# A fused block of cross-attention, self-attention and a feed-forward layer: the same steps in another order on all five queues

## The chip, the cores and the metric

The kernel runs on the 8 cores of one Trainium2 chip. The batch of 64 sequences is divided by batch, 8 to a core; the cores exchange nothing. The metric is the device time in microseconds of the slowest core.

## The reference, cut to what matters

```python
x = x + xattn(ctx_1024, layernorm(x), mask)     # x [64,64,256], ctx [64,256,256]
x = x + attn(layernorm(x))
x = x + ffn(layernorm(x))

def xattn(src, dst, mask):                      # 16 heads of 16
    q, k, v = dst @ Wq.T, src @ Wk.T, src @ Wv.T
    scores = q k^T + rel_bias[:, bucket(j - i)]
    scores = where(mask, scores, -1e9)
    return (softmax(scores) @ v) @ Wo.T

def attn(x):                                    # 16 heads of 64, 2 null keys, causal, alibi
    xn = layernorm(x) * g + b
    q, (k, v) = xn @ Wq, x @ Wkv                # null keys and values put in front
    sim = 8 * l2norm(q) * q_scale @ (l2norm(k) * k_scale)^T + alibi
    return softmax(causal(sim)) @ v @ Wout

def ffn(h):                                     # 8 experts, rank 16, top 2
    s = softmax(h @ gate_w.T + gate_b); top = top_k(s, 2); val = sum of the two
    for the two chosen experts e:
        out += val * (relu(h @ wi.T + bi + (h @ A[e].T) @ B[e].T) @ wo.T + bo)
```

## The kernel before

A core works on 4 units (`u` = 0 to 3) of 2 sequences, 128 rows of x each. A unit passes three phases, and units overlap: while unit 1 is in its x phase, unit 0 is in its a phase, and so on. The phases are cut into steps with names; a token such as `x_scores.1.3` is the step `x_scores` of unit 1 with the number 3.

The **x phase** is the cross-attention. `load`, `load_ctx` fetch x with the mask, and the context. `x_split_ctx` splits the context into a high and a low float16 part (ScalarE the high one, GpSimd the low one, a tensor-tensor over 128x1024); every product of float32 matrices is made of three float16 matmuls (`mm3`). `x_k`, `x_v`, `x_q` are the projections, after them come copies on ScalarE (`x_copy_k`, `x_spread_q`) and the low parts on VectorE (`x_split_k`, `x_spread_q`). q and k then go out to HBM (`stack_q_out`, `stack_k_out`) and back in another layout into `qst` and `kst` (`stack_q_in`, `stack_k_in`); `stack_mask` writes the mask rows of `kst`. There are 16 score tiles a unit, in 8 pairs: `x_scores` (pair, TensorE, bank `ps_s`), `x_bias` (tile, VectorE: adds the relative bias from `bias`, keeps the maximum), `x_exp` (tile, ScalarE), `x_turn_probs` (pair, TensorE, `ps_t`), `x_copy_probs` (pair, ScalarE), `x_pv` (TensorE, four times a unit). `x_invert`, `x_turn_inv`, `x_copy_inv`, `x_split_inv`, `x_spread_inv`, `x_copy_weights`, `x_weigh`, `x_merge`, `x_out`, `x_residual` finish the unit. The first scores of the next unit reuse `ps_s` and wait for `x_split_inv` and for that unit's stacks.

The bias table is made once: `setup_table` (TensorE, then a copy by VectorE), `store_table` writes it to HBM in 32 copies (640 KB), and `gather_bias` reads four shifted pieces back, waiting for the store to land. Unit 0's first `x_bias` waits for the gather.

The **a phase** is the self-attention: two layer norms (`a_stats`, `a_rstd` on GpSimd, `a_norm` on VectorE; results `a_x` and `a_n`), `a_turn`, `a_k`, `a_q`, `a_v`, lengths of the heads (`a_lengths` on VectorE, `a_length` on GpSimd, `a_unit` on VectorE), `a_turn_kq`, `a_place_keys`, `a_spread`, `a_scores`, `a_bias`, `a_softmax_top`, `a_exp`, `a_softmax_end`, `a_turn_probs`, the null keys (`a_scale_nulls` on GpSimd, `a_turn_nulls`), `a_pv`, `a_out`, `a_residual`. The **f phase** is the feed-forward layer: `f_norm`, `f_turn`, `f_z`, `f_logits`, `f_exp`, `f_route` (13 small operations of VectorE), `f_turn_z`, `f_first`, `f_relu`, `f_second`, `f_split_hid`, `f_y`, `f_final`, `store`.

Twelve weights are fetched by `piece.0` to `piece.11` and split into high and low parts by `split_hi` and `split_lo` (ScalarE and VectorE for 0 to 8, GpSimd in three steps for 9 to 11). `piece.4` is a_wq, 5 a_wk (it lands in the place of `f_wo`), 6 a_wv, 7 a_wo, each 1 MB; 8 is f_zw, 9 f_wi, 10 f_loraB, 11 f_wo. `setup_consts` issues fifteen small loads, alibi last. The null values need `null_values_hi`/`_lo`, `null_project` and `null_projected` (`nv`). `warm_up` and `keep_warm` are matmuls whose result nobody reads (four of 128x512 in each `keep_warm`); `keep_warm.0` waits for the last unit's `a_copy_v`.

What sets the order is the table `ORDER` alone: one string for each of SyncE (the transfer queue), TensorE, ScalarE, VectorE and GpSimd. Each engine's program walks its own string and calls the step's function, which first waits for the semaphores that its data need. The engines run their strings strictly in order, so a step that waits holds all that stand behind it:

```python
        def order(engine):

            return [(step, [int(n) for n in at_unit]) for step, *at_unit in
                    (token.split(".") for token in ORDER[engine].split())]
...
            for step, args in order("dve"):
                steps[step](*args)
```

## Time and profile before

| | |
|---|---|
| timed runs | 264.51, 266.77, 278.86 us, median 266.77 |
| profiled execution, slowest core (its span; the page gives no other time of it) | 265.3 us |
| other cores | 260.6 to 265.2 us |
| TensorE busy | 203.3 us (77%) |
| VectorE busy | 180.6 us (68%) |
| ScalarE busy | 151.5 us (57%) |
| GpSimd busy | 91.9 us (35%) |
| mean TensorE clock granted | 0.929 of full speed |
| transfers | 23.55 MB, 17322 packets |

The span runs from the first to the last instruction of a core. Busy shares are averages over stretches with different limits. In a timeline each row is one instruction or several merged (x2), and the brackets behind it give the idle time of that engine just before and the work that ended it. A row of the table of stretches has start and end, the length, the busy time of TensorE's matmuls, its weight loads, VectorE, ScalarE and GpSimd with their instructions in brackets, the granted clock, the share of time in which the DMA engines are busy, and GB/s.

### The profile page before, as it was taken

To read this page: it belongs to the slowest core of one execution; us is meant where nothing else is said; L and a number is where in the kernel's file an instruction comes from. 1 tells how busy PE (TensorE), PEld (TensorE's weight loads), DVE (VectorE), ACT (ScalarE), POOL (GpSimd) and SP (SyncE) were. 2 spreads that over 40 slices of the span, in tenths; PEclk is the share of its full clock that TensorE was granted. 3 is DMA by queue.
4 is the path that set the end of the run, shared out by engine and by line. 5 is a ranking of instruction groups with operands and counts; after the bars stand their busy time and mean duration, and the time that the engine had idled before them with its cause. 6 is when DMAs were issued, how large, how long until landed. Compare 5 with 4: busy or idle time off the path is not lost.

```text
span 265.3 us, 5645 instructions; the slowest of 8 cores (260.6 to 265.3 us)
## 1 busy us (share of the span) xinstructions
PE 203.3 (77%) x2201; PEld 141.2 (53%) x2201; DVE 180.6 (68%) x459; ACT 151.5 (57%) x368; POOL 91.9 (35%) x104
## 2 busy tenths in 40 slices
PE   0790342877578984848999989899899799989794
PEld 0260211655345553626577768666676574678383
DVE  0544452388388879898858979859999768745523
ACT  3444221899466994439977759768848526251120
POOL 5520420009937798436510001248024910101000
PEclk9997595679857999979999999999999999999999
DMA  5993999995670100640002540000000000000000
GB/s 165 215 302 66 241 208 337 265 337 165 185 245 1 42 0 22 170 130 5 0 2 69 151 121 4 2 21 0 2 2 0 2 21 2 2 2 0 20 2 20
DMA packets 17322, 23.55 MB, mean 89 GB/s; under 512 B 2152, under 2 KB 13840, under 8 KB 17296
## 3 DMA queue, kind: packets, MB, share of 16 engines
q1 hardware_dynamic: 17296, 23.20, 31.2%
q8 instruction: 17, 0.28, 0.4%
q14 instruction: 9, 0.07, 0.1%
HBM read 17.82 MB, written 4.33 MB: 83 GB/s over the span
## 4 chain that ended last, share of the span: by engine, by line
PE 31%; DVE 26%; ACT 12%; SPq 8%; issue 8%; DMA 7%; POOL 6%; DVEq 0%; ACTq 0%; POOLq 0%
SPq L483 5%; POOL a_len L1654 3%; PE ps_t L697 3%; DMA kst<-k_hbm 3%; DVE S L1313 3%; ACT S L1039 3%; PE ps_f L569 3%; DMA q_hbm<-qT 2%; PE ps_f L571 2%; PE ps_f L570 2%; PE ps_p L569 2%; PE ps_p L570 2%; PE ps_p L571 2%; PE ps_s L683 2%; DMA mask<-in_mask 2%
## 5 line engine op out<-in xcount | busy, mean ns | idle before, releaser
L1039 ACT ACTIVATE S<-S,x_nmx 128x256 f32<-128x256 f32 x64 | 32.2, 506 | 13.4 <-DVE x_nmx L1313 12.9
L1313 DVE CUSTOM_DVE_ANT_0 S<-ps_s,bias 128x256 f32<-128x256 f32 x64 | 24.9, 419 | 20.3 <-PE ps_s L683 15.0
L1654 POOL TENSOR_TENSOR a_len<-a_len,half 128x8 f32<-128x8 f32 x16 | 29.3, 1831 | 1.3
L683 PE MATMUL ps_s<-kst,qst 128*128 128x256 f16 x64 | 14.4, 313 | 16.2 <-DMA kst<-k_hbm 6.9
L697 PE MATMUL ps_t<-ident,S 128*128 128x128 f32 x128 | 22.7, 307 | 2.9 <-ACT pT L1055 2.5
L1055 ACT ACTIVATE pT<-ps_t 128x512 f32<-128x512 f32 x32 | 19.0, 594 | 3.9 <-PE ps_t L697 3.8
L697 PEld LDWEIGHTS ps_t<-ident,S 128*128 128x128 f32 x128 | 16.6, 158 | 6.9 <-issue 3.1
L1660 POOL TENSOR_TENSOR aN<-aS,a_sum 128x128 f32<-128x128 f32 x4 | 3.8, 938 | 41.6 <-DVE a_sum L1433 41.6
L683 PEld LDWEIGHTS ps_s<-kst,qst 128*128 128x128 f16 x64 | 5.9, 107 | 21.4 <-issue 12.6
L1397 DVE TENSOR_TENSOR a_raw<-a_raw,a_len 128x512 f32<-128x512 f32 x16 | 12.9, 808 | 3.6 <-POOL a_len L1654 3.4
L592 PE MATMUL ps_o<-wq 128*128 128x512 f16 x56 | 13.2, 379 | 0.7 <-ACT stage L1124 0.7
L1390 DVE TENSOR_REDUCE a_len<-a_work 128x8 f32<-128x512 f32 x16 | 10.9, 681 | 2.4 <-ACT a_work L1110 2.3
L1039 ACT ACTIVATION_READ_ACCUMULATOR S<-S,x_nmx 128x1 f32 x64 | 12.4, 193 | 0.0
L569 PE MATMUL ps_f<-zT,f_loraB 128*128 128x128 f16 x56 | 11.2, 220 | 0.9 <-ACT f_h L1176 0.7
L715 PE MATMUL ps_o<-pT,v 128*32 128x128 f32 x256 | 11.1, 296 | 0.3 <-ACT pT L1055 0.3
L570 PE MATMUL ps_f<-zT,f_loraB 128*128 128x128 f16 x56 | 11.2, 219 | 0.0
L571 PE MATMUL ps_f<-zT,f_loraB 128*128 128x128 f16 x56 | 11.2, 219 | 0.0
L570 PE MATMUL ps_f<-fT,f_wi 128*128 128x128 f16 x56 | 10.8, 219 | 0.0
L571 PE MATMUL ps_f<-fT,f_wi 128*128 128x128 f16 x56 | 10.8, 219 | 0.0
L569 PE MATMUL ps_f<-fT,f_wi 128*128 128x128 f16 x56 | 10.8, 219 | 0.0
L569 PE MATMUL ps_p<-xnT,wq 128*128 128x128 f16 x12 | 2.7, 249 | 10.6 <-DVE xnT L1277 10.6
L1602 POOL TENSOR_SCALAR f_wi<-stage 128x1024 f16<-128x1024 f32 x2 | 2.3, 1144 | 24.4 <-DMA stage<-in_f_wiT 24.4
(317 smaller groups left out, 697.8 us busy)
## 6 DMA issues: line engine op xcount, KB each, us to landing
ctxT<-in_ctxT SPq DMA_DIRECT2D x4, 512.0 KB, 7.3
k_hbm<-kT SPq DMA_DIRECT2D x4, 512.0 KB, 5.7
kst<-k_hbm SPq DMA_DIRECT2D x4, 512.0 KB, 6.4
kst<-negm SPq DMA_DIRECT2D x4, 256.0 KB, 3.6
a_work<-in_a_wq SPq DMA_DIRECT2D x1, 1024.0 KB, 8.8
q_hbm<-qT SPq DMA_DIRECT2D x8, 128.0 KB, 4.2
bias<-table SPq DMA_DIRECT2D x4, 256.0 KB, 8.6
qst<-q_hbm SPq DMA_DIRECT2D x4, 256.0 KB, 4.5
```

The costliest lines, as they stand in the source:

```text
L483: sp.dma_start(dst, src).then_inc(sem["consts"], 16)
L569: mm(to, left(0), right(0), start=start, stop=False, **flags)
L570: mm(to, left(0), right(1), start=False, stop=False, **flags)
L571: return mm(to, left(1), right(0), start=False, stop=stop, **flags)
L592: mm(ps_o[:], wq[:, 0, 0, 0:P], wq[:].rearrange("p k c n -> p (k c n)")[:, 0:512], start=True, stop=True)
L683: last = mm(ps_s[:, t % 2 * TK:(t % 2 + 1) * TK], qst[:, pair, b, :], kst[:, pair, b, :], start=True, stop=True)
L697: last = turn(ps_t[:, (t % 2 * 2 + c) * P:(t % 2 * 2 + c + 1) * P], S[:, t % S_BUFS, c * P:(c + 1) * P], ident[:])
L1039: go(S[:, t % S_BUFS, :], S[:, t % S_BUFS, :], ACT.Exp, bias=x_nmx[:, t:t + 1], scale=-1.0, accum_out=x_sum[:, t:t + 1]).then_inc(sem["exp ...
L1055: go(pT[:, first:first + 2].rearrange("p t c m -> p (t c m)"), ps_t[:], ACT.Copy)\
L1313: nc.vector.tensor_tensor_reduce(out=S[:, t % S_BUFS, :], in0=ps_s[:, t % 2 * TK:(t % 2 + 1) * TK], in1=bias[:, pair, :], scale=-1.0, scal ...
L1397: tt(a_raw[:, which, heads], a_raw[:, which, heads], a_len[:, which, heads].unsqueeze(2).broadcast_to([P, 8, AD]), ALU.mult)\
L1654: tt(ln, ln, half[:, 0:8], ALU.pow).then_inc(sem["a_len"], 1)
```

## The change

Only the five strings of `ORDER` differ. Each holds the same tokens as before, in another order; no function, wait, buffer or shape is changed. A line of TensorE's string, and GpSimd's first:

```diff
     pe="""
-    setup_table x_k.0.0 x_turn.0 x_k.0.1 warm_up x_q.0 x_v.0.0 x_v.0.1 x_turn.1 x_q.1 x_k.1.0 null_turn x_k.1.1
+    x_k.0.0 setup_table x_turn.0 x_k.0.1 warm_up x_v.0.0 x_v.0.1 x_q.0 x_k.1.0 x_scores.0.0 x_turn.1 x_q.1
...
     pool="""
-    setup x_mask.0 x_split_ctx.0 x_rstd.0 x_mask.1 x_rstd.1 setup_nulls_a x_split_ctx.1 setup_nulls_b split_hi.9.0
+    x_split_ctx.0 setup x_rstd.0 x_mask.0 setup_nulls_a x_mask.1 x_split_ctx.1 x_rstd.1 setup_nulls_b
```

The file is six lines longer, so each line number is 6 higher in the changed kernel (L1313 is L1319).

**The transfer queue before unit 0's first scores.** The queue of SyncE from the last constant (alibi) on. Before:

```order
L483 DMA alibi<-in_c_alibi 128x1056
L460 DMA q_hbm<-qT 128x2x256 x2
L450 DMA k_hbm<-kT 128x4x512
L545 DMA bias<-table 32x8x256 x4
L440 DMA qst<-q_hbm 64x2x1024
L440 DMA qst<-q_hbm 32x2x1024
L440 DMA kst<-k_hbm 32x2x2048
L440 DMA kst<-k_hbm 64x2x2048
```

In the changed kernel (`x_ld` and `mask` with them are unit 1's, `ctxT` unit 1's context, `kst<-negm` the mask rows):

```order
L489 DMA alibi<-in_c_alibi 128x1056
L420 DMA x_ld<-in_x 128x256
L424 DMA mask<-in_mask 32x128
L456 DMA k_hbm<-kT 128x4x512
L431 DMA ctxT<-in_ctxT 128x1024
L446 DMA kst<-k_hbm 32x2x2048
L446 DMA kst<-k_hbm 64x2x2048
L466 DMA q_hbm<-qT 128x2x256 x2
L440 DMA kst<-negm 32x8x512
L521 DMA table<-hT 512x1x320
L446 DMA qst<-q_hbm 64x2x1024
L446 DMA qst<-q_hbm 32x2x1024
L551 DMA bias<-table 32x8x256 x4
```

k's way out now comes first, and its way back before q goes out; the mask rows and the store of the table, which stood ahead of the constants, now stand between q's way out and its way back, and the gather of the bias comes last. Not in these rows: a_wk (`f_wo<-in_a_wkv`) moved from behind this piece to ahead of `x_ld` of unit 0, and the loads of unit 2's context, f_zw and f_loraB moved behind unit 1's stacks.

**From unit 0's last tiles to unit 1's first, VectorE.** Two `ISA` rows are one `x_bias`; `nv` is `null_projected`. Before:

```order
L1313 ISA S,x_nmx<-ps_s,bias 128x256
L1313 ISA x_nmx 128x1
L1251 SCALAR_TENSOR_TENSOR f_zw<-f_h,f_zw 128x272
L1324 RECIPROCAL x_inv<-x_sum 128x2x16
L1331 SCALAR_TENSOR_TENSOR x_invT<-ps_s,x_invT 64x128
L1244 SCALAR_TENSOR_TENSOR nv<-ps_a,nv 32x256 x2
L1313 ISA S,x_nmx<-ps_s,bias 128x256
L1313 ISA x_nmx 128x1
```

In the changed kernel:

```order
L1319 ISA S,x_nmx<-ps_s,bias 128x256
L1319 ISA x_nmx 128x1
L1330 RECIPROCAL x_inv<-x_sum 128x2x16
L1337 SCALAR_TENSOR_TENSOR x_invT<-ps_s,x_invT 64x128
L1319 ISA S,x_nmx<-ps_s,bias 128x256
L1319 ISA x_nmx 128x1
L1319 ISA S,x_nmx<-ps_s,bias 128x256
L1319 ISA x_nmx 128x1
L1346 TENSOR_TENSOR o_all<-ps_o,o_all 128x512
```

The split of f_zw and the null rows have left the place between the two units; both now stand just ahead of unit 1's fifteenth tile. The split of a_wk, which stood after unit 0's eighth tile, now stands ahead of the first, and unit 1's `x_spread_q` and `x_split_k`, which stood ahead of the first tile, stand among unit 0's tiles.

**GpSimd at unit 0's two layer norms.** `a_rs` are the two operations of `a_rstd`; VectorE's `a_norm` waits for the second. Before:

```order
L1621 TENSOR_SCALAR a_rs<-a_mv 128x1
L1623 TENSOR_TENSOR a_rs<-a_rs,half 128x1
L1616 TENSOR_TENSOR f_loraB<-aS,f_loraB 128x1024
L1621 TENSOR_SCALAR a_rs<-a_mv 128x1
L1623 TENSOR_TENSOR a_rs<-a_rs,half 128x1
```

In the changed kernel:

```order
L1608 TENSOR_SCALAR f_loraB<-aS 128x1024
L1615 TENSOR_SCALAR aS<-aS 128x1024
L1622 TENSOR_TENSOR f_loraB<-aS,f_loraB 128x1024
L1627 TENSOR_SCALAR a_rs<-a_mv 128x1
L1629 TENSOR_TENSOR a_rs<-a_rs,half 128x1
L1627 TENSOR_SCALAR a_rs<-a_mv 128x1
L1629 TENSOR_TENSOR a_rs<-a_rs,half 128x1
L1627 TENSOR_SCALAR x_rs<-x_mv 128x1
L1629 TENSOR_TENSOR x_rs<-x_rs,half 128x1
```

The remainder of f_loraB, which stood between the two norms' steps, now stands ahead of both; unit 2's statistics and context remainder follow them directly. In the same way the context remainder of unit 3, which stood directly behind unit 1's second `a_rstd`, now stands behind unit 1's second `a_length`.

In the tail, `keep_warm.0` stood behind the last unit's first `a_scores` and `keep_warm.1` to `.6` behind its second; now `.0`, `.1` and `.2` stand ahead of the first, and `f_first.2.0` and `f_second.2.0` have moved ahead of `a_turn_probs.3.0`. `f_logits.2` and `f_route.2` of VectorE moved ahead of `a_bias.3.0`.

## Rows read from the trace of the kernel before

**Rows 1.** The page: busy engines, and the bandwidth in 40 slices of 6.63 us.

```profile
PE 203.3 (77%) x2201; PEld 141.2 (53%) x2201; DVE 180.6 (68%) x459; ACT 151.5 (57%) x368; POOL 91.9 (35%) x104
...
GB/s 165 215 302 66 241 208 337 265 337 165 185 245 1 42 0 22 170 130 5 0 2 69 151 121 4 2 21 0 2 2 0 2 21 2 2 2 0 20 2 20
```

**Rows 2.** Busy time in five stretches of the span, slowest core.

```profile
0.00:44.30 44.30, 17.92 (x91) 8.75 (x91) 16.64 (x29) 14.69 (x25) 13.69 (x21) 0.85 0.83 211
44.30:71.30 27.00, 18.46 (x151) 13.41 (x152) 16.54 (x40) 20.57 (x49) 11.72 (x7) 0.81 0.82 261
71.30:122.00 50.70, 38.86 (x351) 24.54 (x347) 43.16 (x93) 33.22 (x86) 31.82 (x34) 0.87 0.29 82
122.00:193.30 71.30, 65.19 (x833) 48.39 (x833) 57.83 (x184) 56.84 (x154) 20.84 (x25) 1.00 0.12 35
193.30:265.30 72.00, 62.87 (x786) 46.11 (x783) 46.41 (x115) 26.19 (x56) 13.82 (x18) 1.00 0.02 7
```

**Rows 3.** Timeline of the transfer queue (SPq): start, length, line, transfer.

```profile
15.72 3.41 SPq L483 DMA_DIRECT2D f_gb<-in_f_gb  x1
...
24.80 0.94 SPq L460 DMA_DIRECT2D q_hbm<-qT  x2
...
26.32 2.90 SPq L545 DMA_DIRECT2D bias<-table  x4
31.74 3.21 SPq L440 DMA_DIRECT2D qst<-q_hbm  x2
```

**Rows 4.** Transfers: issues, KB each, median us to landing.

```profile
bias<-table SPq DMA_DIRECT2D x4, 256.0 KB, 8.6
...
f_wo<-in_a_wkv SPq DMA_DIRECT2D x1, 1024.0 KB, 8.9
...
table<-hT SPq DMA_DIRECT2D x1, 640.0 KB, 11.6
```

**Rows 5.** Timeline of VectorE from 44 to 72 us; idle before in brackets.

```profile
44.34 0.42 DVE L1313 CUSTOM_DVE_ANT_0 S<-ps_s,bias 128x256 f32<-128x256 f32 x1 [6.24 <-PE ps_s L683]
...
52.11 2.29 DVE L1251 SCALAR_TENSOR_TENSOR a_wk<-f_wo,a_wk 128x2048 f16<-128x2048 f32 x1
...
62.78 0.41 DVE L1313 CUSTOM_DVE_ANT_0 S<-ps_s,bias 128x256 f32<-128x256 f32 x1
...
63.84 2.10 DVE L1251 SCALAR_TENSOR_TENSOR f_zw<-f_h,f_zw 128x272 f16<-128x272 f32 x1 [0.64 <-ACT f_zw L997]
...
67.26 0.88 DVE L1244 SCALAR_TENSOR_TENSOR nv<-ps_a,nv 32x256 f16<-32x256 f32 x2
71.33 0.42 DVE L1313 CUSTOM_DVE_ANT_0 S<-ps_s,bias 128x256 f32<-128x256 f32 x1 [3.19 <-PE ps_s L683]
```

**Rows 6.** Timeline of VectorE before 44 us: unit 1's q.

```profile
34.36 0.86 DVE L1293 SCALAR_TENSOR_TENSOR qT<-ps_p,qT 64x256 f16<-64x256 f32 x2
```

**Rows 7.** The page: groups of ScalarE (busy, mean ns).

```profile
L1039 ACT ACTIVATE S<-S,x_nmx 128x256 f32<-128x256 f32 x64 | 32.2, 506 | 13.4 <-DVE x_nmx L1313 12.9
...
L1055 ACT ACTIVATE pT<-ps_t 128x512 f32<-128x512 f32 x32 | 19.0, 594 | 3.9 <-PE ps_t L697 3.8
```

**Rows 8.** Timeline of VectorE: three layer norms of the same shape.

```profile
79.32 2.22 DVE L1261 TENSOR_SCALAR a_x<-x,a_mv,a_rs 128x256 f32<-128x256 f32 x1
...
84.15 0.43 DVE L1261 TENSOR_SCALAR a_n<-a_x,a_mv,a_rs 128x256 f32<-128x256 f32 x1
...
113.21 2.20 DVE L1261 TENSOR_SCALAR a_n<-a_x,a_mv,a_rs 128x256 f32<-128x256 f32 x1 [0.45 <-POOL a_rs L1623]
```

**Rows 9.** Timeline of GpSimd at the first of them.

```profile
79.26 2.12 POOL L1616 TENSOR_TENSOR f_loraB<-aS,f_loraB 128x1024 f16<-128x1024 f32 x1
```

**Rows 10.** Timeline of TensorE in the tail: a_scores, fillers, turned probabilities.

```profile
218.39 0.70 PE L842 MATMUL ps_a<-akT,aqT 64*64 64x66 f32 x32
...
223.37 4.48 PE L592 MATMUL ps_o<-wq 128*128 128x512 f16 x20
...
229.12 0.66 PE L853 MATMUL ps_a<-ident,aqT 128*128 128x128 f32 x4 [0.19 <-DVE aqT L1436]
```

208 lines of the change are left out of this document (107 added, 101 removed).

## Prediction

> **What bounds the kernel now.** I read the busy shares first, then cut the span at the points where the arithmetic of a new unit begins, then read the idle time in front of single instructions there. TensorE is busy 77% of the span and nothing else comes near [rows 1], but the table of stretches [rows 2] shows five different regimes. Up to 44.3 us TensorE works 17.9 us and VectorE 16.6 us: this is the transfer queue's stretch (DMA 83% busy, 211 GB/s). From 44.3 to 71.3 us (unit 0's sixteen score tiles and the step into unit 1) no engine is full: VectorE 16.5 of 27.0 us, ScalarE 20.6. From 71.3 to 122.0 us VectorE works 43.2 of 50.7 us (85%). From 122.0 to 193.3 us TensorE works 65.2 of 71.3 us (91%). After that TensorE is busy 62.9 of 72.0 us, but part of that is filler matmuls, and what ends last is the chain of the last unit. So an earlier start is worth its full length only if the later stretches don't need more time for what they are handed.
>
> The sum is made against the span of 265.3 us of the slowest core [rows 2]; the page gives that execution no other time of its own. The median of the three timed runs, 266.77 us, is 1.5 us above it, and I carry the change in microseconds over to the median.
>
> **Part 1: the transfer queue before the first tile.** In the old order SyncE issues fifteen small constant loads ahead of unit 0's q, one of which (f_gb, at 15.72) holds the queue 3.41 us; q goes out only at 24.80, the bias gather at 26.32, and q is asked back at 31.74 [rows 3]. The fifth slice of the bandwidth line (26.5 to 33.2) moves 241 GB/s and the fourth (19.9 to 26.5) only 66, where the five others of the first six stand at 165, 215, 302, 241 and 208, 226 on average [rows 1]. There the engines were starved by the issue of small loads. 44.3 us at 211 GB/s are 9.35 MB; by the order, some 0.95 MB of it are weights queued behind the last thing that the scores need, so 8.4 MB had to move. The new order puts the 1 MB of a_wk [rows 4] in front of the constants, so 9.45 MB must move, but the megabyte lies in the queue while the constants are issued, and fills the hole. If the rate is then the 226 GB/s of the other slices, the last of it lands at 9.45 / 0.226 = 41.8 us, and with some 0.5 us to the first bias operation that is 42.3, against 44.34 [rows 5]. **Term: -2.0 us.** Lower bound: 9.45 MB at the 261 GB/s of the second stretch [rows 2] plus the 2 us before the first bytes come, 38.2, which the queue's waits for its own landings won't allow; I take 40.5 as the early end (-3.8). The late end is the rival below.
>
> On VectorE and TensorE this start stays covered: in the old order VectorE stood idle 6.24 us before 44.34 [rows 5]. Into this hole goes the second half of the a_wk split (2.29 us, same group); unit 1's q and k leave it.
>
> **Part 2: unit 0 and the step into unit 1.** VectorE's first bias operation of unit 1 starts at 71.33 after 3.19 us idle, which the scores matmul ended, 27.0 us after unit 0's first and 8.1 us after unit 0's last has ended (62.78 and 0.41) [rows 5]. The stack of q and k for unit 1 was behind 4 MB of weights and the context of unit 2. The new queue has moved a_wk to the front and unit 2's context, f_zw and f_loraB behind this stack: 1.5 to 2 MB less in front of it, at 261 GB/s 6 to 7 us, so the transfer no longer is the last. What is last then is the arithmetic from unit 0's last bias on: one exp and one copy of turned probabilities, 0.51 and 0.59 [rows 7], and about six smaller steps (reciprocal, two turns, the copy of the inverse and its rest, the spreading, the scores) that I take at 0.3 to 0.6 each, in between these two rows and the shortest rows of the timeline; in all some 4.2 us, where before it took 8.1. Gain 3.9. Against it the tiles themselves: the a_wk split (2.29) leaves the loop, but unit 1's q and k rests enter (0.86 for q [rows 6], two for k that I take as as long together, the small constant steps, estimated at as much as q): some 1.3 us more on VectorE. Sum **-2.6 us**. Between 0 (the stack is still last) and -4.
>
> **Part 3: 71.3 to 122.0 us.** VectorE is 85% full here, so what it is given costs time. It is given the f_zw split (2.10) and the two null rows (0.88) [rows 5] that used to hide in the 8.1 us of part 2, and is rid of unit 3's statistics, 0.6: **+2.35 us**. Second, two operations of this stretch take five times their normal length: the layer norm a_x at 79.32 took 2.22 us and a_n at 113.21 took 2.20, while the same shape takes 0.43 at 84.15 [rows 8]. Beside the first GpSimd runs a tensor-tensor of 2.12 us from 79.26 [rows 9], beside the second the context remainder of the same length. In the new order GpSimd finishes that remainder of f_loraB before the two small steps that these norms wait for, and has moved unit 3's context behind the nulls, so neither pair can start together. At most 3.6 us come back; at least none, if the moved operation meets another one. I take half, **-1.8 us**, since five other long GpSimd operations stay in this stretch and two of them change their partners.
> The Trainium skill ("SBUF — State Buffer", Who interferes with whom) says that VectorE and GpSimd share one pair of ports as an exclusive lock, and that an operation in a two-port mode blocks fully rather than sharing. The 2.22 us beside a 2.12 us operation fit this. By that rule the move gives the whole 3.6 us back where the new neighbour reads PSUM, and nothing where it has two SBUF inputs; the sum would be 1.8 us lower or higher.
> Unit 2's q and k are also computed earlier on TensorE (before the last turned probabilities of unit 1 instead of after), but its scores stand behind a_k and the nulls of unit 0 in both orders, so I count nothing, -3.5 as the end (half the 7.5 us in which VectorE idles here), +3 if VectorE stands for unit 2's x, which it now asks for ten operations earlier.
>
> **Part 4: 122.0 to 193.3 us.** The same steps, but for one each way, lie in this stretch in both orders. TensorE idles 6 us in it. I find no transfer that turns late: k of unit 3 now waits behind its q, but 11 us of TensorE work stand in front of the scores that need it. **0**, ends -3 and +4.
>
> **Part 5: the tail.** Three of the fillers, which take 4.48 us for five groups, 0.9 each [rows 10], now stand before the last unit's first a_scores, together with the z step and the last a_v; TensorE is full there, so a_scores starts some 2.5 us later against the end of the x part. From a_scores (218.39) to the turned probabilities (229.12) the old order needs 10.7 us [rows 10], because the routing of unit 2, 3.3 us of VectorE, lay inside the softmax. It now lies before it: 8.9, -1.8. And one f_first and f_second of unit 2 take the fillers' place inside that wait rather than following it: -1.35. Sum **-0.65 us**, ends -3 and +2.
>
> **Sum.** -2.0 - 2.6 + 2.35 - 1.8 + 0 - 0.65 = -4.7 us: 260.6 us of span, 262.1 us on the median, 1.8% faster. 2% of 266.77 us is 5.3 us, about what a measurement of this kernel can tell from no change.
>
> **Rivals.**
> *A, faster:* the full 3.6 us of the norms come back (1.8 more) and VectorE's idle time between 71.3 and 122 halves (3.5 more), because unit 2 arrives early. That is -10.0 in all, 256.8 us on the median; with either half alone it is 259 to 260. For it speaks that 7.5 us of idle in short gaps is what an order can remove; against it that every step there has its turn on four engines.
> *B, no change:* the earlier start is real but is spent: unit 1 starts 4.6 us earlier and VectorE, or a later wait for a transfer, makes it up by 122 us. 266.5 us. For it: the stretches behind are 85 and 91% full.
> *C, slower:* the store of the bias table. The old order issued it ahead of the constants and had it long when the gather needed it; it took 11.6 us to land [rows 4]. Now it stands behind the read of k, which waits for k's own landing, behind q and the mask, so it is issued at about 27.5 to 28.5 (an estimate: q's low part is ready near 26, since x of unit 0 now comes behind 2.7 MB, 12 us at 226 GB/s, and the a_wq and a_wk splits stand ahead of q on ScalarE; the four issues behind it take 0.5 each), and the gather waits for it. If it again takes 11.6 us, the gather is issued from 40.1 to 43.0 (2.90 us [rows 3]) and lands 8.6 us later [rows 4]: first bias operation at 51.6, +7.3 instead of -2.0, in all -4.7 + 9.3 = +4.6 us, 271.4 us. It decides from a first bias operation at 47.0 on; before that the kernel still is faster. Against it: 11.6 us was with some 2 MB queued ahead, now it is 1.3 MB.
>
> **Chances.** Forecast 0.40 (259 to 265), A 0.25, B 0.17, C 0.18. Faster by over 2% (under 261.4): A and a third of the forecast, 0.39. Slower by over 2%: under half of C, 0.08. The rest, 0.53, within. The range takes in A down to 256.5 and C up to 270.5.
>
> **What the profile after would show.** The first bias operation at 40.5 to 44; f_gb or its neighbours holding the queue 3 us or more while a_wk loads, and no slice near 66 GB/s before 40 us; the scores of unit 1 starting without a transfer as the last thing waited for, near 66.5 us; a_x and a_n norms near 0.43 us; the first x bias of unit 2 near 117; 9 us from the last a_scores to its turned probabilities. I am wrong if the bias gather ends the wait for the first tile after 47 us, if the total idle time of VectorE from 71 us on grows by more than 4 us, or if the last unit's a_scores starts more than 28 us after x_out.

## The result: 2.2% slower

The changed kernel takes 271.33 us (median of 5 runs, 271.09 to 274.31), the kernel before 266.94 us beside it; the ratio of their times is 1.022, with a 95% interval of 1.015 to 1.029. The forecast was 262.1 us, with a range up to 270.5. The ratios, here and below, leave out the executions in which the cores of one die ran at a lower granted clock and the whole took longer; the medians keep them (old_queue_new_engines below has 278.07, its undisturbed runs 269.28 and 271.09).

The page of the changed kernel: busy times, the bandwidth in 40 slices of 6.77 us, and the chain that ended last, by engine.

```profile
PE 205.7 (76%) x2201; PEld 141.1 (52%) x2201; DVE 169.6 (63%) x459; ACT 150.3 (56%) x368; POOL 91.3 (34%) x104
...
GB/s 160 199 278 135 253 140 172 238 263 116 79 176 215 154 25 40 45 209 140 4 2 1 138 186 9 4 4 19 2 2 0 2 0 23 2 2 0 19 2 19
...
PE 41%; DVE 19%; DMA 15%; ACT 10%; issue 5%; POOL 5%; SPq 3%; DVEq 0%; ACTq 0%; POOLq 0%
```

VectorE works 11 us less than in [rows 1], and the kernel is slower. The hole of 66 GB/s has been replaced by 135, 140 and 172 in three of the slices before 50 us. The table of stretches, cut at the same events as [rows 2] (first x_bias of unit 0, 1 and 2, last unit's x_out; slowest core, which is core 0 now):

```profile
0.00:56.10 56.10, 17.86 (x84) 8.72 (x84) 15.21 (x20) 14.41 (x19) 11.39 (x18) 0.81 0.85 197
56.10:85.00 28.90, 21.02 (x166) 14.14 (x167) 14.93 (x46) 19.71 (x52) 11.57 (x9) 0.72 0.58 169
85.00:130.90 45.90, 38.64 (x338) 24.18 (x337) 34.65 (x95) 33.88 (x88) 28.86 (x30) 0.89 0.36 101
130.90:199.40 68.50, 65.11 (x834) 48.17 (x833) 58.09 (x185) 55.41 (x152) 25.12 (x30) 1.00 0.12 36
199.40:270.80 71.40, 63.08 (x787) 45.87 (x783) 46.70 (x115) 26.92 (x59) 14.37 (x18) 0.99 0.02 7
```

Against [rows 2] the stretches changed by +11.8, +1.9, -4.8, -2.8 and -0.6 us. So 13.7 us are lost before unit 1's first tile and 8.2 are won behind it: two results that nearly cancel, both larger than any term of the prediction.

**The start.** The transfer queue (start, length, line, transfer), which answers to [rows 3]; the last three rows are unit 1's. A transfer has an issue, the time that the queue spends on it, and a landing, the time from its issue until its data are there:

```profile
5.02 0.43 SPq L502 DMA_DIRECT2D f_wo<-in_a_wkv  x1
5.49 0.47 SPq L420 DMA_DIRECT2D x_ld<-in_x  x1
...
25.66 0.38 SPq L456 DMA_DIRECT2D k_hbm<-kT  x1
...
28.86 1.06 SPq L446 DMA_DIRECT2D kst<-k_hbm  x2
32.20 1.26 SPq L466 DMA_DIRECT2D q_hbm<-qT  x2
33.50 0.67 SPq L440 DMA_DIRECT2D kst<-negm  x1
34.22 0.61 SPq L521 DMA_DIRECT2D table<-hT  x1
35.39 5.08 SPq L446 DMA_DIRECT2D qst<-q_hbm  x2
43.35 1.80 SPq L551 DMA_DIRECT2D bias<-table  x4
...
75.03 1.23 SPq L446 DMA_DIRECT2D qst<-q_hbm  x2
76.35 1.02 SPq L446 DMA_DIRECT2D kst<-k_hbm  x2
77.46 0.62 SPq L440 DMA_DIRECT2D kst<-negm  x1
```

VectorE over the same time; each bracket is idle time and what ended it. The rows are x_stats of unit 0, the copy that makes the bias table ready for its store, the low part of q, unit 1's x_norm and x_split_turned, and the first x_bias, which answers to the first of [rows 5]:

```profile
17.78 0.43 DVE L1261 BATCH_NORM_STATS2 x_st<-x_ld 128x6 f32<-128x256 f32 x1 [6.29 <-DMA x_ld<-in_x]
...
18.35 0.45 DVE L1219 COPY hT<-ps_s 16x320 f32<-16x320 f32 x1
...
32.21 0.86 DVE L1299 SCALAR_TENSOR_TENSOR qT<-ps_f,qT 64x256 f16<-64x256 f32 x2 [4.49 <-ACT qT L1039]
...
40.64 0.41 DVE L1267 TENSOR_SCALAR x_n<-x_ld,x_mv,x_rs 128x256 f32<-128x256 f32 x1 [5.25 <-POOL x_rs L1629]
...
46.66 0.42 DVE L1283 TENSOR_TENSOR xnT<-ps_p,xnT 128x256 f16<-128x256 f32 x1 [3.41 <-ACT xnT L1018]
...
56.13 0.42 DVE L1319 CUSTOM_DVE_ANT_0 S<-ps_s,bias 128x256 f32<-128x256 f32 x1 [7.92 <-DMA bias<-table]
```

The chain of waits names three transfers on the way to that first tile, and one on the way to unit 1's (start, length):

```profile
5.49 12.27 DMA x_ld<-in_x
...
34.22 9.12 DMA table<-hT
44.70 11.41 DMA bias<-table
...
77.46 7.08 DMA kst<-negm
```

x of unit 0 lands 12.3 us after its issue, behind the megabyte of a_wk. Its q is ready only at 33.1, where the kernel before had it at 23.1: in the new strings v stands ahead of q on TensorE, and the high part of a_wk ahead of it on ScalarE (1.90 us from 29.62). The table's store has had its data since 18.8, but it stands behind q and the mask rows in the queue and goes out at 34.2. The read of k, asked for when k has landed, was issued by 29.9 and held nothing more up here. The gather waits for the store's landing, and its last part lands 11.4 us after its issue. That is rival C's mechanism, 4.5 us worse than rival C had it: the first tile starts at 56.1, not 51.6. On all eight cores the gather is what the first tile waits for.

**The cores differ.** Of the changed kernel's cores the fastest and the slowest (span, clock), and below it the first x_bias of the fastest, core 2:

```profile
core 0: 270.8 us, clock 0.910
...
core 2: 259.5 us, clock 0.919
```

```profile
45.76 0.43 DVE L1319 CUSTOM_DVE_ANT_0 S<-ps_s,bias 128x256 f32<-128x256 f32 x1 [2.25 <-DMA bias<-table]
```

The first tile starts between 45.8 and 56.1 us on the eight cores (in the kernel before between 41.6 and 44.6), and a core that starts 10.4 us later ends 11.3 us later. From unit 1's first x_bias to VectorE's last operation it is 182 to 186 us on all eight; before it was 191 to 193. So a late start isn't made up, and the later part is faster for every core, whenever it starts.

**The norms and the tail.** Unit 0 to 3's norms (count, min/median/max of a duration in ns), for [rows 8]:

```profile
L1267 DVE TENSOR_SCALAR a_x<-x,a_mv,a_rs x4: 380/404/411, 92.2 to 201.4; 128x256 f32<-128x256 f32 x4
...
L1267 DVE TENSOR_SCALAR a_n<-a_x,a_mv,a_rs x4: 405/410/415, 94.9 to 203.5; 128x256 f32<-128x256 f32 x4
```

And TensorE at the last unit's first a_scores and its turned probabilities, for [rows 10]:

```profile
228.27 0.70 PE L848 MATMUL ps_a<-akT,aqT 64*64 64x66 f32 x32
...
236.21 0.62 PE L859 MATMUL ps_a<-ident,aqT 128*128 128x128 f32 x4
```

### The profile page after: what moved, and what is told of

It reads as the page before. It is cut to its first block, busy times and chain, and to the rows that moved or that the text cites. A ratio compares the mean times of both kernels' runs of the same rounds, so it can differ in the third digit from the quotient of the medians.

```text
span 270.8 us, 5645 instructions; the slowest of 8 cores (259.5 to 270.8 us)
## 1 busy us (share of the span) xinstructions
PE 205.7 (76%) x2201; PEld 141.1 (52%) x2201; DVE 169.6 (63%) x459; ACT 150.3 (56%) x368; POOL 91.3 (34%) x104
## 4 chain that ended last, share of the span: by engine, by line
PE 41%; DVE 19%; DMA 15%; ACT 10%; issue 5%; POOL 5%; SPq 3%; DVEq 0%; ACTq 0%; POOLq 0%
DMA x_ld<-in_x 5%; DMA bias<-table 4%; PE ps_p L575 4%; PE ps_p L576 3%; PE ps_p L577 3%; DMA table<-hT 3%; PE ps_t L703 3%; DVE S L1319 3%; PE ps_f L575 3%; PE ps_f L577 3%; PE ps_f L576 3%; DMA kst<-negm 3%; ACT S L1045 2%; PE ps_o L598 2%; POOL a_len L1660 2%
## 5 line engine op out<-in xcount | busy, mean ns | idle before, releaser
L1319 DVE CUSTOM_DVE_ANT_0 S<-ps_s,bias 128x256 f32<-128x256 f32 x64 | 25.5, 420 | 20.5 <-DMA bias<-table 7.9
L1660 POOL TENSOR_TENSOR a_len<-a_len,half 128x8 f32<-128x8 f32 x16 | 28.0, 1752 | 1.3
L689 PE MATMUL ps_s<-kst,qst 128*128 128x256 f16 x64 | 13.7, 299 | 18.3 <-DVE x_nmx L1319 14.0
L575 PE MATMUL ps_p<-ctxS,wk 128*128 128x512 f16 x16 | 8.1, 504 | 21.6 <-DVE wk L1257 11.6
L689 PEld LDWEIGHTS ps_s<-kst,qst 128*128 128x128 f16 x64 | 5.9, 104 | 23.1 <-DVE x_nmx L1319 15.7
L575 PEld LDWEIGHTS ps_p<-ctxS,wk 128*128 128x128 f16 x16 | 1.9, 118 | 23.9 <-DVE wk L1257 11.6
L598 PE MATMUL ps_o<-wq 128*128 128x512 f16 x56 | 13.9, 380 | 0.0
L1396 DVE TENSOR_REDUCE a_len<-a_work 128x8 f32<-128x512 f32 x16 | 10.7, 679 | 2.5 <-ACT a_work L1116 2.5
L1638 POOL TENSOR_TENSOR ctxS<-ctxT,ctxS 128x1024 f16<-128x1024 f32 x4 | 8.5, 2125 | 8.8 <-ACT ctxS L1012 8.8
L1403 DVE TENSOR_TENSOR a_raw<-a_raw,a_len 128x512 f32<-128x512 f32 x16 | 10.7, 677 | 0.8 <-POOL a_len L1660 0.8
L577 PE MATMUL ps_f<-fT,f_wi 128*128 128x128 f16 x56 | 10.8, 219 | 0.0
L576 PE MATMUL ps_f<-fT,f_wi 128*128 128x128 f16 x56 | 10.8, 219 | 0.0
## 6 DMA issues: line engine op xcount, KB each, us to landing
a_work<-in_a_wq SPq DMA_DIRECT2D x1, 1024.0 KB, 13.7
```

What stands on the lines that cost most here:

```text
L575: mm(to, left(0), right(0), start=start, stop=False, **flags)
L576: mm(to, left(0), right(1), start=False, stop=False, **flags)
L577: return mm(to, left(1), right(0), start=False, stop=stop, **flags)
L598: mm(ps_o[:], wq[:, 0, 0, 0:P], wq[:].rearrange("p k c n -> p (k c n)")[:, 0:512], start=True, stop=True)
L689: last = mm(ps_s[:, t % 2 * TK:(t % 2 + 1) * TK], qst[:, pair, b, :], kst[:, pair, b, :], start=True, stop=True)
L1319: nc.vector.tensor_tensor_reduce(out=S[:, t % S_BUFS, :], in0=ps_s[:, t % 2 * TK:(t % 2 + 1) * TK], in1=bias[:, pair, :], scale=-1.0, scal ...
```

## The experiments

All are orders of the same tokens. "Old" is the order of the kernel before, "changed" that of the kernel after. Ratios are to the kernel before on the same chip; a point is 1% of its time (2.7 us). The first tile is the range of the first x_bias over the eight cores of the profiled execution.

| kernel | median us | ratio, 95% interval | first tile us |
|---|---|---|---|
| x_first | 271.83 | 1.014 (1.006 to 1.021) | 48.0 to 53.7 |
| table_early | 272.90 | 1.017 (1.008 to 1.026) | 47.5 to 54.9 |
| both_early | 273.31 | 1.019 (1.009 to 1.030) | 46.7 to 56.0 |
| mask_too | 273.29 | 1.019 (1.013 to 1.024) | 48.7 to 56.1 |
| queue_mended | 270.26 | 1.009 (1.005 to 1.013) | 48.2 to 53.1 |
| old_start_new_rest | 260.21 | 0.971 (0.964 to 0.979) | 40.9 to 45.2 |
| new_queue_old_engines | 269.95 | 1.011 (1.007 to 1.014) | 47.9 to 54.6 |
| old_queue_new_engines | 278.07 | 1.011 (1.004 to 1.017) | 49.2 to 53.3 |
| gpsimd_start | 265.81 | 0.997 (0.993 to 1.000) | 46.4 to 50.7 |
| mask_first_new_engines | 269.24 | 1.007 (1.003 to 1.012) | 46.4 to 49.7 |
| late_table | 262.80 | 0.980 (0.975 to 0.986) | 43.4 to 47.2 |
| old_two_norms | 265.90 | 0.993 (0.990 to 0.997) | 39.6 to 44.1 |
| gpsimd_rest | 269.36 | 1.010 (1.006 to 1.015) | 40.9 to 44.1 |
| new_from_unit_2 | 269.44 | 1.005 (1.001 to 1.009) | 41.9 to 44.4 |
| seam_mended | 263.60 | 0.986 (0.981 to 0.991) | 40.5 to 44.3 |
| constants_behind | 262.50 | 0.981 (0.977 to 0.986) | 41.5 to 47.3 |
| ways_back_first | 260.96 | 0.976 (0.971 to 0.981) | 40.9 to 45.7 |

### Single moves in the changed queue

**x_first**

```diff
-piece.3 piece.0 load_ctx.0 piece.1 piece.2 load_ident load_rel piece.5 load.0 piece.4
+piece.3 piece.0 load_ctx.0 load.0 piece.1 piece.2 load_ident load_rel piece.5 piece.4
```

> The changed kernel with one token of SyncE's string moved: x and the mask of unit 0 (load.0) go out third and fourth after the first two weights and the context, instead of tenth behind the 1 MB of a_wk. Theory 1 (x came late, at 17.8 us, VectorE in order held the k and q parts behind it, and every transfer from k's way out on was late): k goes out near 20 instead of 25.7 us, q near 25 instead of 32.2, the gather some 7 us earlier, first x_bias of the slowest core near 48 instead of 53 to 56, time 271.3 - 7 = 264.3 us. Theory 2 (the table's store behind q is what costs, and x matters little): q is not what the gather waits for, the store still goes out behind the mask rows; less than 3 us come back, 268.5 us or more.

**table_early**

```diff
-setup_consts load.1 stack_k_out.0 load_ctx.1 stack_k_in.0 stack_q_out.0 stack_mask.0 store_table
+setup_consts load.1 store_table stack_k_out.0 load_ctx.1 stack_k_in.0 stack_q_out.0 stack_mask.0
```

> The changed kernel with one token of SyncE's string moved: the store of the bias table goes out right behind unit 1's x, near 20.5 to 21 us instead of 34.2, while x of unit 0 still stands behind a_wk. Theory 2: the gather is no longer held by the landing of the table (it was issued at 43.4, 2.9 us after q's way back); it goes out at 40.5 or a little earlier, first x_bias 3 to 5 us earlier, 267 us. Theory 1: the queue is still late from k's way out on (25.7 us), so at most those 3 us come back, and most of the 9 us stay: 268 to 270 us.

**both_early** has both moves.

> The changed kernel with both moves: x of unit 0 ahead of the third weight, and the table's store behind unit 1's x. If the two causes add up, the first x_bias of the slowest core comes near 44 to 45 us and the whole delay of 9 us comes back: 262 us. If one hides the other (the queue waits for either alone anyway), it is no better than the better of the two single moves, 264 to 265 us.

None brought the start back. Against the changed kernel's 1.022 the ratios fell by 0.3 to 0.9 points, which is within the intervals. x_first came out as theory 2 had it (less than 3 us back), but table_early, where theory 2 wanted 3 to 5 us back, gave less still, and the two together gave no more. x_first shows why. Its queue, slowest core:

```profile
21.96 0.38 SPq L452 DMA_DIRECT2D k_hbm<-kT  x1
...
28.32 1.06 SPq L442 DMA_DIRECT2D kst<-k_hbm  x2
29.42 1.10 SPq L462 DMA_DIRECT2D q_hbm<-qT  x2
...
35.40 4.46 SPq L442 DMA_DIRECT2D qst<-q_hbm  x2
41.04 1.80 SPq L547 DMA_DIRECT2D bias<-table  x4
```

k goes out 3.7 us earlier and takes longer to land, q goes out 2.8 us earlier and is asked back at the same time. In both_early the slowest core sent k at 22.77, behind the 640 KB of the table's store, and asked for it at 33.34; there this read did hold q, which was ready at 29.9 and went out at 34.4. What is taken out of one wait is found in the landing of the next. GpSimd held a second chain, in x_first too:

```profile
36.72 0.61 POOL L1643 TENSOR_SCALAR negm<-mask 32x512 f16<-32x512 uint8 x1 [11.03 <-DMA kst<-negm]
```

It waits for the landing of unit 0's mask rows, and unit 1's x_norm, which VectorE has in front of the first tile, waits for it.

**mask_too** adds stack_mask.0 behind store_table to both_early; **queue_mended** moves the gather and q's way out ahead of k's way back as well:

```diff
-load.1 store_table stack_k_out.0 load_ctx.1 stack_k_in.0 stack_q_out.0 stack_mask.0 stack_q_in.0 gather_bias
+load.1 store_table stack_mask.0 stack_k_out.0 load_ctx.1 gather_bias stack_q_out.0 stack_k_in.0 stack_q_in.0
```

> The kernel both_early with the mask rows of unit 0 sent right behind the table's store as well, k's way back still ahead of q's way out. Theory (in both_early GpSimd waited at x_mask for the landing of the mask rows, near 36.7 us and later, and VectorE's x_norm of unit 1, ahead of the first tile, for GpSimd: 9 to 12 us idle): this wait goes, and the cores that started at 46.5 to 47.5 us start 2 to 3 us earlier; the cores whose first tile waits for the gather (52 to 56 us) stay, since the gather is still behind k's landing and q's: time 270 us or more. Rival (the mask held everything): all cores near 45, 263 us.

> The changed kernel with the queue's first part mended and all four engines' strings as changed: x of unit 0 third, the table's store and the mask rows right behind unit 1's x (near 20 to 22 us), then k's way out, the context, the gather of the bias, q's way out, and only then k's way back and q's way back. Theory (the order of the queue alone made the start late: stores behind a read that waits for its own landing): the gather is out before 34 us, the slowest core's first x_bias near 43 to 45, time 261 to 263 us. Rival (the engines' own new order holds it: q's low part is ready only at 29.6 us in the profiles with x early, where the old queue sent q at 24.8, and VectorE has the a_wk split and unit 1's norm ahead of the first tile): q is back near 40, first x_bias at 47 or later, 265 us or more.

mask_too came out as expected for the time (270 us or more), but no core started earlier: 48.7 us at the earliest, 46.7 in both_early. queue_mended gives 1.3 points of the 2.2 back, in time and start as the rival had it. On the slowest core the queue, and VectorE's low part of q:

```profile
31.97 2.63 SPq L547 DMA_DIRECT2D bias<-table  x4
34.65 1.95 SPq L462 DMA_DIRECT2D q_hbm<-qT  x2
```

```profile
29.59 0.86 DVE L1295 SCALAR_TENSOR_TENSOR qT<-ps_f,qT 64x256 f16<-64x256 f32 x2 [4.29 <-ACT qT L1035]
```

The rival's cause is part of it. q is ready at 30.5, late by the engines as it said, and then stands another 4.2 us behind the queue's own wait for the table's landing and the gather's issue. Its way back is asked for at 43.6, and VectorE stood at x_split_turned of unit 1 until 51.6, behind TensorE's x_scores.0.0, which waits for q.

### The change in two halves

**old_start_new_rest**: old up to the first tile of unit 1 (SyncE up to unit 1's stacks, GpSimd up to a_rstd.0.0), changed behind. Against the changed strings, the start is the old one; against the old strings, SyncE's seam reads:

```diff
-stack_q_in.1 stack_k_in.1 piece.10 load_ctx.3 piece.11 load.2 stack_mask.2 stack_q_out.2 load.3 stack_k_out.2
+stack_q_in.1 stack_k_in.1 piece.10 load.2 piece.11 stack_mask.2 stack_q_out.2 load_ctx.3 stack_k_out.2
```

> All five strings: the old order up to unit 1's first score tile (SyncE up to unit 1's stacks, GpSimd up to unit 0's first a_rstd), the changed order for everything behind. Theory: the changed order is worth 7 to 8 us from unit 1's first x_bias on, whatever the start (in the trace of the changed kernel the stretch from there to the end takes 184 us on the cores that start at 73 us and on those that start at 85, against 192 in the old): 266.9 - 7.5 = 259.4 us. Rival (slack: the later stretches only made up for a late start, and an early start is not handed on): 265 to 267 us.

2.9% faster than the kernel before, 5% faster than the changed kernel. Its stretches, cut as above (slowest core, 257.3 us):

```profile
0.00:45.20 45.20, 17.93 (x91) 8.78 (x91) 17.02 (x29) 14.61 (x25) 14.95 (x21) 0.84 0.86 215
45.20:71.40 26.20, 20.01 (x169) 13.95 (x169) 15.87 (x41) 21.07 (x50) 12.03 (x7) 0.76 0.80 256
71.40:117.50 46.10, 38.26 (x326) 23.92 (x327) 33.37 (x91) 33.06 (x85) 26.35 (x30) 0.85 0.32 90
117.50:185.90 68.40, 65.18 (x835) 48.18 (x834) 58.07 (x186) 55.63 (x152) 26.05 (x30) 1.00 0.12 37
185.90:257.30 71.40, 63.07 (x786) 45.82 (x783) 46.69 (x115) 26.98 (x59) 14.35 (x18) 1.00 0.02 7
```

Unit 1 starts at the same time as in [rows 2], and the last three stretches take the same 46, 68.5 and 71.4 us as in the changed kernel: the gain is the later order's own, and not slack. No version that I tried was faster. In two places the seam isn't clean: unit 2's context remainder on GpSimd and VectorE's f_zw split and null rows stay at their old places, in the stretch before.

### Which part of the start

**new_queue_old_engines**: old_start_new_rest with the changed SyncE string up to load_pick, the mask rows behind load.1. **old_queue_new_engines**: the changed kernel with the old SyncE string up to unit 1's stacks, and

```diff
-act: x_copy_v.0.1 split_hi.5 x_spread_q.0      dve: x_norm.1 split_lo.5 x_split_turned.1
+act: x_exp.0.4 split_hi.5 x_copy_probs.0.1     dve: x_bias.0.7 split_lo.5 x_bias.0.8
```

> The kernel old_start_new_rest (260.2 us) with SyncE's string as changed up to load_pick, but the mask rows right behind unit 1's x (in the changed place the old engines' order would wait in a circle); TensorE, ScalarE, VectorE and GpSimd start in the old order. Theory (the queue makes most of the 11 us between 260.2 and 271.3): x of unit 0 lands at 16 to 18 us again, VectorE, which asks for it first, stands there, the table's store goes out behind q, first x_bias of the slowest core at 52 or later, 268 us or more. Rival (the engines' new order makes most of it): first x_bias at 47 or earlier, under 264 us.

> The changed kernel with SyncE's string in the old order up to unit 1's stacks, and only the split of a_wk moved back on ScalarE and VectorE to behind unit 0's fifth exp and eighth bias tile (in the changed place it would wait for a load behind the q that waits for it); everything else on the four engines as changed. Theory (the queue makes most): the first x_bias comes at 43 to 47 us, at most 3 us later than with the old engines, because TensorE computes v ahead of q, and the time is 261 to 263 us. Rival (the engines' order makes most): q goes out near 29 instead of 20 to 25 us, first x_bias at 48 or later, 266 us or more.

Each run bears out the theory that its own half makes most of the loss, so as rivals both fail: each half alone costs 4.0 points and the two together 5.1 (1.011 and 1.011 against 0.971 with neither and 1.022 with both). The halves overlap instead of adding up. My reading is that the start is one chain through five in-order strings, and a string that doesn't fit the others holds it. Two displaced steps show how.

**gpsimd_start**: old_start_new_rest with

```diff
-pool: setup x_mask.0 x_split_ctx.0 x_rstd.0 x_mask.1 x_rstd.1
+pool: x_split_ctx.0 setup x_rstd.0 x_mask.0 x_mask.1 x_rstd.1
```

> old_start_new_rest with GpSimd's first steps alone in the changed order: context remainder of unit 0, memsets, x_rstd, and only then the mask rows, which the old order made second. Theory (the queue stands at the mask rows, from 5.1 to about 13.7 us as in the run with the old queue and the new engines): the constants, q and the gather all go out 7 to 8 us later, first x_bias of the slowest core at 50 or later, 266 to 268 us: this one displaced step is as dear as the whole change of the engines. Rival (the load hole behind it takes it up, since the bytes in front have landed anyway): first x_bias at 47 or earlier, under 263.5 us.

2.6 points, between the two expectations. The queue of its slowest core (load_ident, the mask rows, q's way out):

```profile
5.02 0.47 SPq L507 DMA_DIRECT2D ident<-in_c_ident  x1
12.66 0.76 SPq L435 DMA_DIRECT2D kst<-negm  x1
...
30.10 0.94 SPq L461 DMA_DIRECT2D q_hbm<-qT  x2
```

SyncE stands 7.2 us, to 12.66, for mask rows that GpSimd makes at 12.03 and that the scores need only after 40 us (in old_start_new_rest they went out at 6.88), and q goes out 5.3 us later than in [rows 3]. The Trainium skill ("DMA: Bandwidth & Descriptors", Anatomy of one DMA — SWDGE (gpsimd) path) says that any semaphore wait of a DMA happens on the issuing sequencer before dispatch; the rows agree, and show the price of that here.

**mask_first_new_engines**: old_queue_new_engines with `setup x_mask.0 x_split_ctx.0 x_rstd.0 setup_nulls_a x_mask.1` first on GpSimd.

> old_queue_new_engines with GpSimd's first steps back in the old order (memsets, mask rows of unit 0, context remainder, x_rstd; then null keys, mask of unit 1), TensorE, ScalarE and VectorE as changed. Theory (the mask rows were the dear step): the queue goes past them at 6 to 7 us, q, gather and ways back as in the old kernel, first x_bias of the slowest core at 45 to 47, 262 to 263 us. Rival (v ahead of q on TensorE and ScalarE, and q behind k, cost as much again): q out near 29, first x_bias at 49 or later, 266 us or more.

The rival again: the mask rows go out at 6.6 us, but only 0.4 points come back, within the intervals. On core 3 SyncE now stands at the table's store until 13.7 us (10.1 on this core of the old kernel); TensorE's string has x_k.0.0 ahead of setup_table. q goes out at 27.6, not near 29. TensorE's first scores are there at 47.3, and VectorE, which has unit 1's x_split_turned ahead of the first tile, starts it 2.4 us later:

```profile
48.20 0.42 DVE L1279 TENSOR_TENSOR xnT<-ps_p,xnT 128x256 f16<-128x256 f32 x1 [11.27 <-ACT xnT L1014]
48.54 1.22 DVE L1230 TENSOR_TENSOR hT<-f_n,hT 128x1024 f16<-128x1024 f32 x1
49.67 0.42 DVE L1315 CUSTOM_DVE_ANT_0 S<-ps_s,bias 128x256 f32<-128x256 f32 x1
```

**late_table**, rival C alone: old_start_new_rest with

```diff
-load_ctx.1 store_table setup_consts stack_q_out.0 stack_k_out.0 gather_bias
+load_ctx.1 setup_consts stack_q_out.0 stack_k_out.0 store_table gather_bias
```

> The kernel old_start_new_rest with one token of SyncE's string moved: the store of the bias table from ahead of the fifteen constants (10.3 us) to behind k's way out (near 26.5 us), just ahead of the gather, which waits for it. This is the prediction's slower rival alone, on a start that is otherwise the old one. By the rival the landing takes 9 to 11.6 us, the gather goes out at 36 to 38 instead of 26.3, everything behind it (q's and k's way back) too, and the first x_bias comes near 50 instead of 41 to 45: 260.2 + 6.5 = 267 us. Against it: with the queue otherwise empty at 26 us the store lands in 4 to 5 us and the transfers behind it were not bound by the gather's issue; less than 3 us, 263 us.

0.9 points or 2.5 us, not 6.5. On the slowest core the store went out at 22.9 and the gather at 32.0, a landing of 9.1 us as the rival had it; but the constants were out 5 us earlier without the store in front of them, and the first tile waited for k's way back, not for the gather. So on the old start the table's place costs about a quarter of the 11 us between the two kernels that differ in the start alone (260.2 and 271.3). That isn't its share in the changed kernel, as the parts don't add up: putting the store back early there (table_early) gave 0.5 points, within the intervals.

### Which part of the gain behind it

**old_two_norms**: the kernel before with

```diff
-pool: split_scale.10.0 a_rstd.0.0 split_lo.10.0 a_rstd.0.1        x_split_ctx.3 a_scale_nulls.0 a_length.1.0.0 a_length.1.0.1
+pool: split_scale.10.0 split_lo.10.0 a_rstd.0.0 a_rstd.0.1        a_scale_nulls.0 a_length.1.0.0 a_length.1.0.1 x_split_ctx.3
```

> The kernel before with two tokens of GpSimd's string moved, nothing else: the remainder of f_loraB ahead of unit 0's first a_rstd, unit 3's context remainder behind unit 1's second a_length. By the prediction's term a_x at 79 us and a_n at 113 us fall from 2.2 us to 0.43, 3.6 us of VectorE, and if the stretch is bound by VectorE the time falls by that: 267.5 - 3.6 = 263.9 us. Rival (VectorE's time isn't what the stretch ends by, or the moved operations meet others): the norms are short, but the time falls by less than 1.5 us.

-1.8 us (0.7%, outside the noise), half of the 3.6. The stretches say where the other half went. From unit 1's first tile to unit 2's the eight cores take 46.4 us in the mean, where they took 50.0 in the kernel before: the whole 3.6. From there to unit 3's they take 37.2 where they took 35.0. On the slowest core the norms of the prediction fell to 0.41 us each; unit 0's a_n took 0.98, and unit 3's x_norm at 120 us, which now met the moved context remainder, 2.23. So the prediction's term was right for its stretch, and what follows gave half of it back.

**gpsimd_rest**: the kernel before with the changed GpSimd string from a_rstd.0.0 on (f_rstd.0 and f_rstd.1 stay at their old places).

```diff
-pool: ... split_scale.11.0 a_length.0.0.0 ... split_lo.11.0 split_hi.11.1 split_scale.11.1 split_lo.11.1 a_rstd.1.0
+pool: ... a_length.0.0.0 ... split_scale.11.0 split_lo.11.0 a_rstd.1.0 a_rstd.1.1 a_scale_nulls.0 split_hi.11.1
```

> The kernel before with GpSimd's string alone as changed from unit 0's first a_rstd on (but unit 0's f_rstd behind unit 1's lengths, where the old VectorE order needs it); all other strings old. In the trace of before eight VectorE operations between 71 and 122 us took 9.6 us longer than their like beside a long GpSimd operation, in old_start_new_rest one took 0.7. Theory (most of the gain is these meetings, and GpSimd's string made them): 6 us or more of the excess go, the time is 267.4 - 4 to 6 = 261.5 to 263.5 us. Rival (the meetings depend on both strings, others take the place of the removed ones, or the stretch is not bound by VectorE): 265 us or more.

Slower. On the slowest core unit 1's first tile to unit 2's takes 45.4 us, even less than in the changed kernel, and the next stretch to unit 3's 44.7 where it was 34.5 (in the mean of the cores 43.8 and 43.3, before 50.0 and 35.0): f_wo's second half and the context remainder have moved behind 112 us, and the old VectorE and TensorE orders wait for them: VectorE 5.2 us in two waits for the lengths (a_raw) and 5.8 for scores and turned probabilities (2.8 before). So GpSimd's string alone makes the gain of the first stretch; keeping it needs the other strings.

**new_from_unit_2**: old up to unit 2's first tile (GpSimd up to a_length.1.0.1), changed behind; **seam_mended** is the same with unit 3's x back in its place:

```diff
-stack_mask.2 stack_q_out.2 stack_k_out.2 stack_q_in.2 load.3 stack_k_in.2
+stack_mask.2 stack_q_out.2 load.3 stack_k_out.2 stack_q_in.2 stack_k_in.2
```

> All five strings old up to unit 2's first x_bias (GpSimd up to unit 1's lengths), changed from there on. By the traces at equal start the stretch from unit 2's first x_bias to the end is 143.3 us in before and 139.6 in old_start_new_rest: 267.4 - 3.6 = 263.8 us. Rival (that gain was made possible by what unit 1's stretch had done in advance, the split of f_loraB and f_wo later and the context earlier): under 1.5 us, 266 us.

> new_from_unit_2 with one token of SyncE's string moved: unit 3's x goes out right behind q's way out (load.3 ahead of stack_k_out.2), as in the old order. Theory: VectorE's wait of 5.4 us for it goes, the stretch from unit 1's to unit 2's first x_bias is 50 to 51 us as in before instead of 58, and from there on the changed order takes 3.6 to 4 us less than the old: 267.6 - 3.8 = 263.8 us. Rival (the late stretch was short only because it came behind a pause): 266 us or more.

In the first one VectorE stood 5.4 us for that x, which its old string asks for before unit 2's tiles. With the token moved the kernel is 1.4% faster than before, as the theory said: about half of the 2.9% lies behind unit 2's first tile.

### Two tries at a faster start

**constants_behind**: old_start_new_rest with setup_consts behind gather_bias and the steps that use the constants among unit 0's tiles. **ways_back_first**: old_start_new_rest with

```diff
-load_ctx.1 store_table setup_consts stack_q_out.0 stack_k_out.0 gather_bias stack_q_in.0 stack_k_in.0
+load_ctx.1 setup_consts store_table stack_q_out.0 stack_k_out.0 stack_q_in.0 stack_k_in.0 gather_bias
```

> A version meant to be faster: old_start_new_rest with the fifteen constants moved behind the gather of the bias, so that q, k and the gather needn't wait for their issue (10.9 to 24.8 us in the trace of before), and the steps that use the constants (setup_scales, null_values_hi and _lo, setup_biases, null_turn, null_keys) among unit 0's tiles, GpSimd's null keys behind unit 1's context remainder. q's low part is ready near 21 to 22 us: the queue sends it 2.5 to 3 us earlier, the way back, which waits for the landing, comes out under the constants' issue. Expected: first x_bias of the slowest core 2 to 3 us earlier (42 instead of 45), unit 0's tiles 0.5 us longer by what was moved in, 258 us. Rival: what the first tile waits for is the bandwidth (the loads in front are the same bytes), or the constants' 1 MB now stands in front of the way back: 260 us or more.

> A version meant to be faster: old_start_new_rest with the table's store behind the constants (with it behind, in late_table, the constants were out at 19.8 instead of 24.8 us) and the gather of the bias behind the ways back of q and k. q goes out at 22, is asked back at about 29 instead of 31.7, and the gather, out at 31.5, lands 8.6 to 10 us later, at 40 to 42. Expected: first x_bias of the slowest core at 42 to 43 instead of 45, 258 us. Rival (as in late_table: the later store is what ends the wait): first x_bias at 46 to 47, 262 us.

Neither is faster than old_start_new_rest. In constants_behind q went out at 19.7, and the issue of the constants then held its way back until 36.1, 4.4 us later than in [rows 3]. Meanwhile, from 26 to 36 us, the queue moved 145 GB/s, where the kernel before moved 221: the engine that issues was the scarce thing, not the bandwidth. In ways_back_first the first tile is where it was.

## Why the prediction was wrong

- **Part 1, -2.0 predicted, +11.8 measured: the step that failed.** I took bytes over a rate (9.45 MB at 226 GB/s) for the arrival of the last transfer. But the queue stood: 21.2 to 25.7 for k, then for k's landing, for q, for q's landing and the table's. The bound named was bandwidth, and the stretch moved 197 GB/s, less than before. I had noticed that x of unit 0 would come late (near 12 us; it was 17.8) and used it only inside rival C. "On VectorE and TensorE this start stays covered" left out how q is made: it was ready at 33.1 instead of 23.1, and the store and the gather stood behind it. What VectorE has in front of the first tile otherwise (unit 1's norm, the a_wk split) was done 7.9 us before the gather landed on the slowest core, and 2.2 us or more before it on the others; it became the limit only in queue_mended and mask_first_new_engines. The start's order as a whole costs 5.1 points, by old_start_new_rest; how they divide among its steps stays open, as the parts overlap.
- **Rival C** had the side right, nearly the right time (271.4), and only a part of the cause. Alone, on the old start, it costs 2.5 us, as late_table shows. It had the store go out at 27.5 to 28.5 (34.2 measured) and q's low part ready near 26 (33.1); the store's landing was shorter (9.1 for 11.6), the gather's longer. Its total was right by luck, because its start was 4.5 us too early and its rest 3.6 us too slow (-2.7 said for all behind unit 0's first tile, -6.3 measured). The range, up to 270.5, left out the rival's own 271.4. I gave it 0.18 and let a bytes argument hold the chance down.
- **Part 2, -2.6 predicted, +1.9 measured.** The claim was that the stack waits behind 4 MB of weights, and that with fewer bytes in front it is no longer last. (One of the three moved loads wasn't moved: f_loraB stands behind unit 1's stacks in both orders. What was moved, and I didn't list it, is unit 1's mask rows: from ahead of q's and k's ways back to behind them.) It waits for something else: qst and kst exist once, and SyncE can ask for unit 1's only after unit 0's last x_scores (75.0 us here, 60.4 for the mask rows before, in both kernels right at that matmul's end). The transfer is last again: the mask rows of unit 1 went out last, at 77.46, and landed 7.1 us later. From the last x_scores to unit 1's first tile it is 10.0 us, before 11.0, so 1.0 of the 3.9 came. The tiles took 2.9 us more, not 1.3: they started with unit 1's q and k still to be made. The clock differed too. TensorE had worked 5.2 of the 21 us from 35 to 56 us; the granted clock stood at 0.50 there (the 1.2 GHz level) and stayed there to 68 us, and over the stretch it was 0.72, before 0.81 [rows 2]. How much of the 2.9 us is the clock wasn't tried.
- **Part 3, +0.55 predicted, -4.8 measured.** Mechanism right for the norms, sizes wrong, and one term was the same mechanism unseen: the f_zw split's 2.10 us at 63.84 stood beside a GpSimd operation from 63.50 to 65.64. In the changed kernel it takes 0.43 us, so what this stretch was given is +0.7 us (0.43 + 0.88 - 0.6), not +2.35. I had also found only two long operations of VectorE; in the trace of before there are eight between 71 and 122 us that lie beside a GpSimd operation and last 9.6 us longer together than their like (o_all 1.21 and 1.22 for 0.43, x_n 1.24, a_raw 2.60 for 0.69, oT 1.78, the norms 2.22, 0.72 and 2.20). In old_start_new_rest one is left, 0.7 us. VectorE's busy time in the stretch falls from 43.2 to 34.7 us in the changed kernel, though it got the f_zw split and the null rows there, and to 33.4 in old_start_new_rest, where it didn't; the changed kernel's stretch gets 4.8 of that, and the rest is idle time. By the runs two moves of GpSimd's string take 3.6 us out of this stretch and its whole string 6.2 (means of the cores), and over the whole kernel they are worth -1.8 us and +1.0%: to keep the gain took the other strings.
- **Part 4, 0 predicted, -2.8 measured.** Missed: I put this term at nothing because the same steps lie in the stretch. TensorE's 65 us of work are the same; its idle time in the stretch fell from 6.1 to 3.4 us. seam_mended shows that this gain stands by itself. Which of the many small moves made it was not tried.
- **Part 5, -0.65 predicted, -0.6 measured.** As worked out, with both sizes larger: a_scores starts 4.0 us later behind x_out (2.5 said), the turned probabilities come 7.9 us after it instead of 10.7 (8.9 said), and what follows them takes 1.6 us less (1.35 said). My condition "more than 28 us after x_out" was met (29.6) and was a poor test, as it left the other terms out.

## What to carry to other kernels

Where several engines run fixed orders, don't price a move by bytes or busy time: walk the chain to the first result string by string, and ask at each step what stands in front of it and what that waits for. Count an issuing queue as an engine: what stands in it waits with it. Here a store that was ready at 18.8 us went out at 34.2 behind a q that wasn't, and in both_early a read that waited for its own landing held a q that was ready. And when a change has parts with opposite signs, join the old start to the new rest at a seam before judging it: here that turned 2.2% slower into 2.9% faster.
